# Score maxima turned as f32 with the residual taken between the turned maxima; stack and ring loads issued in the third round of the first stage

## What was changed

The maxima stay f32 through TensorE's turn (the f32 transpose writes 16 rows). ScalarE copies them to bf16 in rows 0 to 15 of `mrow`; VectorE then subtracts that copy from the turned maxima into rows 32 to 47, and the matrix that sums both parts (`head_sum`) is built for rows 0 and 32. `mparts` and its two operations are gone. The turn moves two places ahead in TensorE's order, and the residual of x behind the first reduction of b+2 in VectorE's. In the first sequences, the turn and `scores(0, 1, ...)` come ahead of the constants, and the router rows' mean behind the first maxima. `vring` lies over the raw weights of Q, K and V instead of the first stage's buffers, so that SyncE issues the first stack loads and ring loads at the start of the third round of the first stage, ahead of that round's stores.

```diff
@@ -35,7 +35,7 @@
 NP = NB // 2
 PT = 2 * S
 PARTS = 3
-MAX_PARTS = 2
+LOW_AT = 32
 EPS = 1e-5
 ROWS = (3 + 2 + 1) * DK
 VW = PARTS * DK + 1
@@ -216,8 +216,6 @@
     w1raw = late("w1raw", [P, KD, HID], F32)
     w2raw = late("w2raw", [P, MH, D], F32)
 
-    vring = [nc.alloc_sbuf_tensor_at(f"vring{n}", [P, 2, NH, VS], BF16, offset=late.at + n * 2 * NH * VS * 2) for n in range(2)]
-    assert 2 * 2 * NH * VS <= NB * 3 * CROWS
     hot_b = late("hot_b", [P, NB, 3 * CROWS], BF16)
 
 
@@ -251,7 +249,11 @@
 
 
     b_ = Map(after_a)
-    wraw = b_("wraw", [P, 4, KD, D], F32)
+    RING = 2 * NH * VS * 2
+    w_at = b_.at + max(0, 2 * RING - 3 * KD * D * 4)
+    vring = [nc.alloc_sbuf_tensor_at(f"vring{n}", [P, 2, NH, VS], BF16, offset=b_.at + n * RING) for n in range(2)]
+    wraw = nc.alloc_sbuf_tensor_at("wraw", [P, 4, KD, D], F32, offset=w_at)
+    b_.at = w_at + 4 * KD * D * 4
     w_hi = [b_(f"w_hi{n}", [P, KD, D], F32R) for n in range(4)]
     w_lo = [b_(f"w_lo{n}", [P, KD, D], F32R) for n in range(4)]
     vparts = b_("vparts", [P, NB, NH, VS], BF16)
@@ -261,7 +263,6 @@
     p_hi = [b_(f"p_hi{r}", [P, NH, P], F16) for r in range(2)]
     p_lo = [b_(f"p_lo{r}", [P, NH, P], F16) for r in range(2)]
     mneg = [b_(f"mneg{r}", [P, NH], F32) for r in range(2)]
-    mparts = b_("mparts", [P, MAX_PARTS, NH], BF16)
     mrow = [b_(f"mrow{r}", [P, P], BF16) for r in range(2)]
     osum = [b_(f"osum{n}", [P, NH // 2, DK], F32) for n in range(2)]
     orec = [b_(f"orec{n}", [P, NH // 2], F32) for n in range(2)]
@@ -307,7 +308,7 @@
     stored = [sem(f"stored{r}") for r in range(2)]
     ring_landed = [sem(f"ring_landed{n}") for n in range(2)]
     stack_landed = [sem(f"stack_landed{u}") for u in range(4)]
-    s_done, max_done, m_split, mt_done, mrow_ready = (sem(n) for n in ("s_done", "max_done", "m_split", "mt_done", "mrow_ready"))
+    s_done, max_done, mt_done, mhi_ready, mrow_ready = (sem(n) for n in ("s_done", "max_done", "mt_done", "mhi_ready", "mrow_ready"))
     st_done, exp_done, phi_ready, plo_ready = (sem(n) for n in ("st_done", "exp_done", "phi_ready", "plo_ready"))
     pv_done, o_ready, ot_done, othi_ready, otlo_ready = (sem(n) for n in ("pv_done", "o_ready", "ot_done", "othi_ready", "otlo_ready"))
     proj_done, x2_ready, xbo_ready = sem("proj_done"), sem("x2_ready"), sem("xbo_ready")
@@ -418,32 +419,35 @@
                     sp.dma_start(scratch[bass.ds(p, 1), which, m].rearrange("o n d h t -> (d h) (o n) t"),
                                  parts[r][:, m]).then_inc(stored[r], 16)
 
+        def load_values(i, n):
+
+            sp.dma_start(vring[n][:].rearrange("p c h w -> p (c h w)"),
+                         vparts[:, bass.ds(4 * i + 2 * n, 2)].rearrange("p c h w -> p (c h w)")).then_inc(ring_landed[n], 16)
+
         def stage_a(i):
-            last = is_known(i) and i == NP // 2 - 1
-            if last:
+            if is_known(i) and i == NP // 2 - 2:
                 for u in range(4):
                     load_stacks(sp, 0, u)
+                for ready in (wk_lo_ready, wq_lo_ready, wv_lo_ready):
+                    sp.wait_ge(ready, 1)
+                for ready in (v_hi, v_mid, v_lo):
+                    sp.wait_ge(ready, 2)
+                for n in range(2):
+                    load_values(0, n)
             for r in range(2):
                 store(i, r)
 
-        rounds(sp, NP // 2, stage_a, tail=1)
-
-
-        def load_values(i, n):
-
-            sp.dma_start(vring[n][:].rearrange("p c h w -> p (c h w)"),
-                         vparts[:, bass.ds(4 * i + 2 * n, 2)].rearrange("p c h w -> p (c h w)")).then_inc(ring_landed[n], 16)
-
-        for ready in (v_done, v_lo):
-            sp.wait_ge(ready, NP)
-        for n in range(2):
-            load_values(0, n)
+        rounds(sp, NP // 2, stage_a, tail=2)
+
 
         def stage_b(i):
             for u in range(4):
                 sp.wait_ge(st_done, NG * (4 * i + u + 1))
                 load_stacks(sp, i + 1, u)
                 if u >= 2:
+                    if is_known(i) and i == 0 and u == 2:
+                        for ready in (v_hi, v_lo):
+                            sp.wait_ge(ready, NP)
                     sp.wait_ge(pv_done, 8 * i + 4 * (u - 1))
                     load_values(i + 1, u - 2)
                 keep_x2(*shift(i, u, -3))
@@ -699,7 +703,7 @@
             if within(b, NB):
                 act.wait_ge(mt_done, b + 1)
                 need(act, st_done, NG * (b - 1))
-                act.activation(mrow[u % 2][0:MAX_PARTS * NH, :], ps[0:MAX_PARTS * NH, 6, 0:P // 2].bitcast(BF16), ACT.Copy).then_inc(mrow_ready, 1)
+                act.activation(mrow[u % 2][0:NH, :], ps[0:NH, 6, 0:P], ACT.Copy).then_inc(mhi_ready, 1)
 
         def high_o(i, u):
             b = 4 * i + u
@@ -903,7 +907,7 @@
         dve.wait_ge(ident_ready, 1)
         dve.tensor_copy(ident_b[:], ident[:])
 
-        step.then_wait(dve.tensor_tensor(head_sum[:], ident[:, 0:NH], ident[:, NH:2 * NH], ALU.add))
+        step.then_wait(dve.tensor_tensor(head_sum[:], ident[:, 0:NH], ident[:, LOW_AT:LOW_AT + NH], ALU.add))
         dve.tensor_copy(head_row[:], head_sum[:].unsqueeze(2).to_broadcast([P, NH, P])).then_inc(head_ready, 1)
 
 
@@ -1006,23 +1010,19 @@
         def maxima(i, u, g):
             b = 4 * i + u
             if within(b, NB):
+                if g == 0:
+                    need(dve, mt_done, b - 1)
                 dve.wait_ge(s_done, NG * b + g + 1)
                 dve.tensor_reduce(mneg[u % 2][:, GH * g:GH * g + GH], ps[:, 5 + g % 2, :].rearrange("p (h t) -> p h t", h=GH),
                                   AX, ALU.max, negate=True).then_inc(max_done, 1)
 
 
-        def cut_first(i, u):
-            b = 4 * i + u
-            if within(b, NB):
-                dve.wait_ge(max_done, NG * (b + 1))
-                need(dve, mt_done, b)
-                return step.mark(dve.tensor_copy(mparts[:, 0, :], mneg[u % 2][:]))
-
-        def cut_low(i, u, done):
-
-            if within(4 * i + u, NB):
-                step.wait(done)
-                dve.tensor_tensor(mparts[:, 1, :], mneg[u % 2][:], mparts[:, 0, :], ALU.subtract).then_inc(m_split, 1)
+        def low_max(i, u):
+            b = 4 * i + u
+            if within(b, NB):
+                dve.wait_ge(mhi_ready, b + 1)
+                dve.tensor_tensor(mrow[u % 2][LOW_AT:LOW_AT + NH, :], ps[0:NH, 6, 0:P], mrow[u % 2][0:NH, :],
+                                  ALU.subtract).then_inc(mrow_ready, 1)
 
         def sums(c):
             return ps[:, 2 + c, 0:NH // 2 * VW].rearrange("p (h w) -> p h w", w=VW)
@@ -1066,10 +1066,6 @@
                 dve.scalar_tensor_tensor(x2r[u][:], ps[:, 4, 0:D], tg[:, 0:1], rows, ALU.mult, ALU.add).then_inc(x2_ready, 1)
 
 
-        dve.wait_ge(small_landed, 16 * 6)
-        step.then_wait(dve.tensor_reduce(router_mean[:, 0:1], router_rows[:], AX, ALU.add))
-        step.then_wait(dve.tensor_scalar(router_mean[:, 1:2], router_mean[:, 0:1], 1.0 / D, None, ALU.mult))
-        dve.tensor_scalar(router_rows[:], router_rows[:], router_mean[:, 1:2], None, ALU.subtract).then_inc(router_ready, 1)
         def statistics(first, last):
             for b in range(first, last):
                 if b < NB - 4:
@@ -1084,9 +1080,13 @@
 
         for g in range(NG):
             maxima(0, 0, g)
-        cut_low(0, 0, cut_first(0, 0))
-        for g in range(2):
-            maxima(0, 1, g)
+        maxima(0, 1, 0)
+        low_max(0, 0)
+        maxima(0, 1, 1)
+        dve.wait_ge(small_landed, 16 * 6)
+        step.then_wait(dve.tensor_reduce(router_mean[:, 0:1], router_rows[:], AX, ALU.add))
+        step.then_wait(dve.tensor_scalar(router_mean[:, 1:2], router_mean[:, 0:1], 1.0 / D, None, ALU.mult))
+        dve.tensor_scalar(router_rows[:], router_rows[:], router_mean[:, 1:2], None, ALU.subtract).then_inc(router_ready, 1)
 
         dve.wait_ge(bv_done, 1)
         step.then_wait(dve.tensor_tensor(bo_all[:], ps[:, 7, D:2 * D], bo_all[:], ALU.add))
@@ -1104,12 +1104,11 @@
             low_o(*out_)
             maxima(*ahead, 3)
             inverse_o(*back, 0)
-            done = cut_first(*ahead)
-            cut_low(*ahead, done)
             summed = sum_o(*back, 0)
-            residual(*out_)
+            low_max(*ahead)
             norm_o(*back, 0, summed)
             maxima(*further, 0)
+            residual(*out_)
             maxima(*further, 1)
 
             if is_known(i) and 4 * i + u >= NB - 2:
@@ -1121,7 +1120,7 @@
                 step_b(i, u)
 
 
-        step.rounds(NB // 4, stage_b, 4 * (1 + 2), tail=1)
+        step.rounds(NB // 4, stage_b, 4 * 2, tail=1)
 
 
         def ln2_inverse(first, last, n):
@@ -1367,9 +1366,9 @@
         def turn_maxima(i, u):
             b = 4 * i + u
             if within(b, NB):
-                pe.wait_ge(m_split, b + 1)
+                pe.wait_ge(max_done, NG * (b + 1))
                 pe.sem_inc(passed, 1)
```

(28 more changed lines are left out.)

## The computation

```python
def xattn(query, context):              # [16, 128, 256] each
    Q, K, V = query @ Wq + bq, context @ Wk + bk, context @ Wv + bv
    scores = einsum('bhqd,bhkd->bhqk', heads(Q), heads(K)) / sqrt(16)
    attn = softmax(scores, axis=-1)
    return merge(einsum('bhqk,bhkd->bhqd', attn, heads(V))) @ Wo + bo

x = x + tanh(g_xattn) * xattn(layernorm(x), ctx)
# 8 experts, each takes its 33 best tokens of every sequence:
gate_vals, sel_idx = top_k(softmax(layernorm(x) @ router_w.T).T, 33)
x = x + tanh(g_ffn) * scatter_add(gate_vals * (gelu(tokens @ w1 + b1) @ w2 + b2))
```

## Where the time went without the edit

| | |
|---|---|
| median of 3 runs | 441.32 us (438.7 to 442.18) |
| the profiled execution's own time | 439.44 us |
| its span in the profile | 437.7 us |
| busy share TensorE / VectorE / ScalarE / GpSimd | 87% / 73% / 61% / 43% |
| 90 to 100 us, busy of 10 us: TensorE / VectorE / ScalarE / GpSimd | 7.50 / 9.93 / 6.74 / 7.27 us |
| granted TensorE clock, 20 to 50, 50 to 80, 100 to 130 us | 0.94, 0.80, 1.00 of full |

### Its profile

One profiled execution on the slowest core, in us unless ns is written; L12 is line 12 of the kernel. 1 busy time (PEld: TensorE's weight loads), 2 busy tenths in 40 slices (PEclk: granted clock), 3 DMA queues, 4 the chain that ended last, 5 costly groups with the idle time before them and its releaser, 6 DMA issues.

```text
span 437.7 us, 11195 instructions
## 1 busy us (share of the span) xinstructions
PE 379.9 (87%) x3771; PEld 365.6 (84%) x3771; DVE 320.9 (73%) x693; ACT 266.6 (61%) x493; POOL 187.5 (43%) x173
## 2 busy tenths in 40 slices
PE   2899975888787887728699999999999999999895
PEld 2799954778787777717699999999999999999795
DVE  6789874799999999779592847657392938474584
ACT  4589966677787778587753535445353535352595
POOL 2256667587787878328404040311304040400144
PEclk9999988799999999656899999999999999999999
DMA  7466799365646662000204032322305041200022
GB/s 218 158 195 192 196 224 313 99 176 164 178 135 169 181 221 74 24 13 1 97 1 153 40 97 96 96 96 90 101 17 175 0 147 45 96 1 0 13 85 97
DMA packets 39626, 48.95 MB, mean 112 GB/s; under 512 B 3534, under 2 KB 33452, under 8 KB 39596
## 3 DMA queue, kind: packets, MB, share of 16 engines
q1 hardware_dynamic: 37964, 46.99, 35.5%
q10 hardware_dynamic: 1632, 1.57, 1.2%
HBM read 34.79 MB, written 8.39 MB: 99 GB/s over the span
## 4 chain that ended last, share of the span: by engine, by line
PE 59%; DVE 19%; issue 7%; ACT 5%; SPq 4%; DMA 3%; POOL 1%; DVEq 1%; ACTq 0%; POOLq 0%
PE ps L1283 16%; PE ps L1287 16%; PE ps L1285 16%; DVE mneg L1010 3%; DVE mparts L1019 3%; DVE mparts L1025 2%; SPq L343 2%; PE ps L1363 2%; PE ps L1595 2%; DMA vring<-vparts 2%; PE ps L1610 2%; SPq L418 1%; PE ps L1382 1%; DVE o L1048 1%; ACT yrow_hi L880 1%
## 5 line engine op out<-in xcount | busy, mean ns | idle before, releaser
L583 POOL TENSOR_TENSOR w_lo<-w1raw,w_hi 128x2048 fp32r<-128x2048 f32 x7 | 32.2, 4603 | 132.8 <-ACT w_hi L798 132.8
L556 POOL TENSOR_TENSOR p_lo<-p,p_hi 128x512 f16<-128x512 f32 x64 | 73.6, 1159 | 24.8 <-ACT p_hi L731 23.9
L846 ACT ACTIVATE h<-ps,const_t 128x528 f32<-128x528 f32 x64 | 44.9, 701 | 42.4 <-PE ps L1287 42.4
L1255 DVE TENSOR_SCALAR xsel<-ps,const_t 128x528 f32 (+1 forms) x16 | 12.3, 768 | 59.6 <-PE ps L1287 59.6
L1283 PE MATMUL ps<-xs_hi,w_hi 128*128 128x264 f32 x256 | 52.1, 285 | 3.4 <-DVE xs_lo L1210 3.4
L1283 PE MATMUL ps<-h_hi,w_hi 128*128 128x264 f32 x256 | 52.8, 287 | 0.0
L1285 PE MATMUL ps<-xs_lo,w_hi 128*128 128x264 f32 x256 | 52.5, 287 | 0.0
L1287 PE MATMUL ps<-xs_hi,w_lo 128*128 128x264 f32 x256 | 52.5, 286 | 0.0
L1285 PE MATMUL ps<-h_lo,w_hi 128*128 128x264 f32 x256 | 52.1, 285 | 0.0
L1287 PE MATMUL ps<-h_hi,w_lo 128*128 128x264 f32 x256 | 52.1, 285 | 0.0
L1244 DVE TENSOR_TENSOR h_lo<-h,h_hi 128x528 fp32r<-128x528 f32 x64 | 45.4, 709 | 2.2
(11 more groups left out here) (195 smaller groups left out, 1090.8 us busy)
## 6 DMA issues: line engine op xcount, KB each, us to landing
w1raw<-in_L_ffn_w_dram SPq DMA_DIRECT2D x8, 1024.0 KB, 4.8
w2raw<-in_L_ffn_w_dram SPq DMA_DIRECT2D x8, 1024.0 KB, 5.5
vring<-vparts SPq DMA_DIRECT2D x8, 400.0 KB, 3.6
qk_scratch<-qparts SPq DMA_DIRECT2D x16, 192.0 KB, 2.5
qk_scratch<-kparts SPq DMA_DIRECT2D x16, 192.0 KB, 2.9
qst<-qk_scratch SPq DMA_DIRECT2D x16, 192.0 KB, 2.8
kst<-qk_scratch SPq DMA_DIRECT2D x16, 192.0 KB, 3.3
qst<-qk_scratch SPq DMA_DIRECT2D x16, 128.0 KB, 2.9
```

The source lines that it names most:

```text
L556: pool.tensor_tensor(p_lo[r][:, heads, :], p32[:, g], p_hi[r][:, heads, :], ALU.subtract).then_inc(plo_ready, 1)
L583: pool.tensor_tensor(w1_lo[:], w1raw[:], f32(w1_hi[:]), ALU.subtract).then_inc(w1lo_ready, 1)
L846: act.activation(h32[m % 2][:], ps[:, 2 * (m % 2):2 * (m % 2) + 2, 0:HALF], ACT.Gelu, bias=b1_col(e, m)).then_inc(gelu_done, 1)
```

## Forecast, written ahead of the run

VectorE was taken to bound the attention step: 6.8 us falling to 6.0 over 14 steps saves 11 us, and the stage transition (+8 - 8.4) is near zero. Forecast 430 us, range 424 to 438.

## Measured

The edit cost 0.58% of the run time.

The changed kernel takes 441.31 us (median of 20 runs) against 439.09 us for the kernel before (20 runs): ratio 1.0058, 95% interval 1.0032 to 1.0085. It is slower by 0.6%. One run of the kernel before took 722.87 us and is left out of the ratio. The profiled executions have spans of 437.7 us before and 440.9 us after.

The account below looks back on a forecast made before the run.

Parts of the forecast that it names:

- the step of the second stage: Attention stage, one sequence: VectorE sets 6.8 us; dropping cast and subtraction gives 6.0 us, 11 us saved over 14 steps.
- the hand-off that was feared: Second-stage step: the turn, copy, subtract chain passes through three engines and costs back some of the saving; 6.0 us taken.
- the transition between the two stages is about neutral: Between first and second stage: 8 us lost by late stores against 8.4 us given back, near zero.
- lands near 58: First stage, third round: the store issued at 44.75 before goes out at about 54 and lands near 58 us.
- the first stage ends about 8 us later: End of first stage: ScalarE needs the stored buffer back at about 50 us, so the late store costs about 8 us.
- The three gains: Between the stages: ring load done early 5.5 us, stacks there when scores begin 1.9 us, first maxima turn earlier 1 us.
- a way to the other side: Step stays 6.7 us, VectorE waiting for ScalarE's copy; late stores cost 8 us, half returned: about 445 us; over 1% slower 0.06.

## Review

### Why the prediction missed

The forecast was 430 us, range 424 to 438: 11 us saved in the second stage, and nothing lost or gained between the two stages. The changed kernel took 441.31 us, against 439.09 before. Four kernels are compared here by the trace: before; changed; changed with both loads put back (the maxima part alone); before with only the loads moved.

| | before | changed | maxima part alone | loads alone |
|---|---|---|---|---|
| median, us | 439 to 440 | 441.3 | 428.9 | 450.3 |
| ScalarE's wait for the store, us | 0.4 | 13.0 | 0.2 | 12.3 |
| 1st addition of bo, us | 66.0 | 80.9 | 67.6 | 80.3 |
| 3rd addition, us | 82.2 | 93.4 | 82.7 | 91.3 |
| 16th addition, us | 170.6 | 174.5 | 163.8 | 180.5 |
| span, us | 437.7 | 440.9 | 430.6 | 448.4 |

**The main cause.** The 24 loads of the stacks (Q and K as the second stage reads them), issued in the third round of the first stage, stand in SyncE's list ahead of that round's stores. The store of kparts goes out at 56.8 us and lands at 64.2, and ScalarE, which must overwrite the buffer, waits 13.0 us for it. That stops the whole first stage. With the loads moved alone the kernel took 450.3 us, ratio 1.0228; with the loads put back alone it took 428.9 us, ratio 0.9748. The loss of the one part and the gain of the other cancel, and 0.6% of loss is left.

**Right in kind, short in size: the step of the second stage.** The prediction was that VectorE sets the step of 6.8 us, that cutting the maxima costs it 2.0 us, and that the new way takes the step to 6.0 us and saves 11 us. The step fell to 6.24 us, which is 7.3 us over thirteen steps, not 11. The maxima part alone brought 7.1 us in the profiled spans and 10.7 us in the medians; that the medians come so near to 11 is luck, as the steps in the trace give 7.3 us and the rest is not located. Where the 2.0 us went can be added up, though no run tests it: 0.28 us for the new subtraction, 0.72 us of waiting for ScalarE's copy of the turned maxima (the hand-off that was feared), and 0.37 us because the two multiplications of a step that scale the outputs take 533 ns each instead of 348. That leaves 0.6 us; the step fell by 0.56. GpSimd is not what holds the step at 6.24: with its addition of bo cut from 0.75 to 0.23 us the step stayed at 6.19 us. Which link of the loop between TensorE, ScalarE and VectorE does, was not isolated.

**Wrong: "the transition between the two stages is about neutral".** The sum was 8 us lost, because the early loads delay a store whose buffer ScalarE needs back, and 8.4 us given back. What the trace of the changed kernel shows against the maxima part alone, where nothing but the loads differs:

- "lands near 58" and "the first stage ends about 8 us later" are the term that was mis-sized. The last conversion of K starts 16.1 us later (71.69 against 55.61). The issue time was as forecast: the store of qparts goes out at 54.45 us, 54 was said. The landing was not: 4 us were allowed from that issue to the landing of kparts, and it took 9.8 (54.45 to 64.21), 6.49 of them from the last issue, while the stack and ring loads ahead kept the DMA share at 1.03 to 1.13. With 24 tiny DMAs in the place of the stack loads, almost no bytes, ScalarE's wait was 8.1 us; with the real stack loads alone it was 9.8 us, and with the ring behind them 13.0 us.
- Missing altogether: the same traffic delays a load of the context, for which TensorE waits 2.3 us, and ScalarE arrives at its wait 1.1 us later (64.23 - 13.02 = 51.2 against 50.15 us). With the tiny DMAs in the loads' place there is no such wait, and ScalarE arrives at 50.2 us.
- Missing altogether: the clock. After the hole the granted clock is 0.50, and ScalarE's conversions of the last two pairs span 7.5 us (64.23 to 71.69) against 5.5 us with both loads late (50.15 to 55.61), where it is 1.00. TensorE, for which ScalarE waits twice in that time (1.23 and 1.20 us), starts a product every 0.21 us at the lower clock and every 0.12 us at the full one. 13.0 + 1.1 + 2.0 is the 16.1 us.
- The three gains were given back in part: 5.5 us of TensorE's wait for the ring loads, 1.9 us for stacks that are there when the scores begin, 1 us for an earlier first turn of the maxima. 2.7 us are back by the 1st addition of bo (+16.1 becomes +13.3). They come from the stacks and the earlier turn together, and from the clock, which is 0.84 from 70 to 80 us here and 0.66 from 60 to 70 us with both loads late; no run takes the three apart. On the turn the traces show this: ScalarE's first copy of turned maxima starts 5.5 us behind its last conversion of K in the changed kernel, 8.4 us behind it with the loads moved alone, and 7.7 us with the maxima part alone. With the loads late the earlier turn brings next to nothing (that copy starts at 63.33 against 63.47 us before, and the 1st addition comes 1.6 us later).
- Another 2.6 us are back by the 3rd addition (+13.3 becomes +10.7): the wait for the ring, which with the new way of the maxima was only 3.2 us. The early ring loads were not needed for it: with the stacks alone early and the ring loads behind the last store the wait is gone too, and 3.2 us come back between the 1st and the 3rd addition.

In all 16.1 us were lost and 5.4 us given back, where 8 and 8.4 were forecast. The prediction had named a way to the other side, 445 us, with two halves: a step that stays at 6.7 us, and a late store that costs 8 us with only half given back. The first did not come, the second did, with twice the loss and a third of it given back.

On the full queue the Trainium skill, page DMA: Bandwidth & Descriptors, section Queues, rings and completion order, states that an issuing engine's descriptors are consumed in ring order on each DMA engine. The trace agrees: the store issued behind the loads took 6.49 us to land, and such stores have a median of 2.9 us.

One thing stays open. The ratios of the timed runs make 0.9970 for both parts together, and 1.0058 was measured, on another occasion. The difference of 0.9% is beyond the intervals. The spans of the profiled executions add up to within 0.4 us, but the one with the maxima part alone was the slowest of its five executions, 3.4 us above their median, so they do not settle it, and no trace here locates it.

### What to carry to other kernels

A load that is issued early is only free if nothing that stands behind it in the same list is needed soon. So ask for each store behind it when its buffer is written again (here there was no slack: in the kernel before ScalarE already waits 0.44 us for such a store, in the fourth round), and price both the issues (24 times 0.5 us) and the landing on full DMA engines (6.5 us instead of 2.9). The stall also cost the clock behind it, 2 us here.

When a change has two parts, price and run them apart: one was worth -2.5%, the other +2.3%, and together they looked like nothing. And a chain of waits names the engine that ended last, not the bound: GpSimd stood in it with p_lo all through the new steps, and taking 0.5 us from its step moved the step by 0.05.

### What the runs showed of the hardware

Issuing a DMA of 1 KB takes SyncE as long as issuing one of 64 to 192 KB: 24 tiny ones took 12.70 us, the 24 loads of the stacks and their gaps 11.7 us (41.25 to 52.97).

The short operations that cut the maxima were not slow, they were waiting. Timeline of VectorE in the kernel before, and of GpSimd in the same stretch:

```profile
96.60 0.96 DVE L1019 CAST mparts<-mneg 128x16 bf16<-128x16 f32 x1
97.60 1.10 DVE L1025 TENSOR_TENSOR mparts<-mneg,mparts 128x16 bf16<-128x16 f32 x1
```

```profile
96.36 2.31 POOL L556 TENSOR_TENSOR p_lo<-p,p_hi 128x512 f16<-128x512 f32 x2
```

GpSimd's first subtraction ends at about 97.5 us (half of 2.31 behind 96.36), VectorE's cast at 97.56; the second ends at 98.67, VectorE's subtraction at 98.70. At 62.72 us, between two operations of GpSimd, the same subtraction took 0.18 us:

```profile
62.72 0.18 DVE L1025 TENSOR_TENSOR mparts<-mneg,mparts 128x16 bf16<-128x16 f32 x1
```

The Trainium skill, page SBUF — State Buffer, section Who interferes with whom, states that a VectorE instruction with two SBUF inputs contends with a GpSimd instruction that reads SBUF, and that a cast can too, and that the one that starts later is blocked until the other ends; the trace agrees, with a mean of 1103 ns against 0.18 us. The new subtraction, which reads one of its inputs from PSUM, takes 281 ns. The wait did not go altogether: the multiplication that scales the outputs by the inverse sums, with both inputs in SBUF, went from a mean of 348 ns before to 533 ns after. In the new order, with GpSimd's addition of bo cut from 256 to 16 columns, it was 345 ns.
